# DLRM tower: the dots in four steps of 16 groups, the first layer one pick later, the split of pair 6 behind the last dots

### What does this kernel compute?

```python
e = jnp.stack([tbl_0[ids[:, 0]], ..., tbl_25[ids[:, 25]]], axis=1)      # 2048 x 26 x 128
combined = jnp.concatenate([dense[:, None, :], e], axis=1)              # 2048 x 27 x 128
inter = jnp.einsum('bfd,bgd->bfg', combined, combined)
z = inter[:, iu, ju]                                                    # 351 pairs f < g
h = jnp.concatenate([z, dense], axis=1)                                 # 2048 x 479
h = jnp.maximum(h @ W_top1 + b_top1, 0.0)                               # 512
h = jnp.maximum(h @ W_top2 + b_top2, 0.0)                               # 256
y = h @ W_top3                                                          # 2048 x 1
```

### Which lines change?

For pairs 0 to 6 the dots are done in four steps of 16 groups (64 samples) rather than eight steps of 8; the last pair keeps eight steps. Between the picks, the turns and the dots now have lists of their own: the turns stand behind picks 0, 1, 2, 3, 4, 5, 7 and 9, the dots behind 1, 3, 5 and 7 (in the last phase: turns 0, 1, 2, 3, 4, 5, 8, 9 and dots 0, 2, 4, 7). The first layer goes behind pick 6 (was 5) and the second behind pick 8 (was 7). In the list of works after the last phase, the split of pair 6's input goes from ahead of the last dots to behind them. `STEPS`, `H` and `GQ` become functions of the pair where they are used, and a copy out of a bank moves 16 groups.

```diff
--- before.py
+++ after.py
@@ -23,9 +23,10 @@
 Q = P // S
 TPP = 2
 CW = TPP * P
-STEPS = 8
+STEPS = 4
 H = STEPS // TPP
-GQ = TPP * Q // STEPS
+
+LAST_STEPS = 8
 TG = 4
 NK = (NF - 1) // 2
 ROW = NF - 1
@@ -42,8 +43,10 @@
 
 LOADS = [(0, 112), (112, 125)]
 
-SLOTS = [0, 1, 2, 3, 4, 6, 8, 9]
-SOON = [0, 0, 1, 2, 3, 4, 5, 7]
+SLOTS = [0, 1, 2, 3, 4, 5, 7, 9]
+SOON_TURNS = [0, 1, 2, 3, 4, 5, 8, 9]
+DOTS = [1, 3, 5, 7]
+SOON_DOTS = [0, 2, 4, 7]
 OH_HALVES = [(0, -(-OH // 2)), (-(-OH // 2), OH)]
 
 
@@ -94,15 +97,16 @@
     picks = [("pick", v, k) for k in picks_of(v)]
     turns = [("turn", v, tl, j) for tl in range(TPP) for j in range(len(groups_of(v)))]
     between = [[] for _ in range(OH)]
+    for k in range(len(SLOTS)):
+        between[SOON_TURNS[k] if last else SLOTS[k]].append(turns[k])
     for k in range(STEPS):
 
-        between[SLOTS[k]].append(turns[k])
-        between[SOON[k] if last else SLOTS[k]].append(("dots", u, k))
+        between[SOON_DOTS[k] if last else DOTS[k]].append(("dots", u, k))
     if u:
         between[4].append(("split", u - 1))
-        between[5].append(("mlp1", u - 1))
+        between[6].append(("mlp1", u - 1))
         if not last:
-            between[7].append(("mlp2", u - 1))
+            between[8].append(("mlp2", u - 1))
     if u >= 2:
         between[0].insert(0, ("weigh", u - 2))
         between[1].append(("mlp3", u - 2))
@@ -120,8 +124,8 @@
 
 def last_dots_and_perceptrons(pairs):
     u, v = pairs - 2, pairs - 1
-    return [("split", u)] + [("dots", v, k) for k in range(STEPS)] + [
-        ("mlp2", u - 1), ("mlp1", u), ("weigh", u - 1), ("mlp3", u - 1), ("mlp2", u), ("split", v), ("weigh", u),
+    return [("dots", v, k) for k in range(LAST_STEPS)] + [
+        ("split", u), ("mlp2", u - 1), ("mlp1", u), ("weigh", u - 1), ("mlp3", u - 1), ("mlp2", u), ("split", v), ("weigh", u),
         ("mlp1", v), ("mlp3", u), ("mlp2", v), ("weigh", v), ("mlp3", v)]
 
 
@@ -225,6 +229,14 @@
         tables = [(high[k], low[k]) for k in range(OH + EXTRA)]
         raws = [arrived[0:VP, k] for k in range(OH + EXTRA)]
         ids_extra = [h12[:, EXTRA * v:EXTRA * (v + 1)].rearrange("p k n -> p (k n)").bitcast(I32) for v in range(EARLY)]
+
+        def steps_of(u):
+            return LAST_STEPS if u == NP - 1 else STEPS
+
+        def moved_by(t):
+
+            u, tl = divmod(t, TPP)
+            return (u * STEPS + (tl + 1) * steps_of(u) // TPP) // 2
 
         ZR = NF * ROW + 1
         zd = z_dram.rearrange("r s q -> (r s q)")[0:2 * ZR * P].rearrange("(i r s q) -> i r s q", i=2, s=S, q=Q)
@@ -301,8 +313,8 @@
 
             def store_z(t):
 
-                sp.wait_ge(dots_moved[0], (t + 1) * (H // 2))
-                sp.wait_ge(dots_moved[1], (t + 1) * (H // 2))
+                sp.wait_ge(dots_moved[0], moved_by(t))
+                sp.wait_ge(dots_moved[1], moved_by(t))
 
                 if t >= 2:
                     sp.wait_ge(zt_loaded[t % 2], (t // 2) * 16 * (KT + 1))
@@ -415,8 +427,10 @@
 
             def dots(u, k):
 
-                if k % H == 0:
-                    pe.wait_ge(tp_moved, last_of[u, k // H] + 1)
+                half = steps_of(u) // TPP
+                fours = TPP * Q // steps_of(u)
+                if k % half == 0:
+                    pe.wait_ge(tp_moved, last_of[u, k // half] + 1)
                 if k == 0:
                     pe.wait_ge(dense_moved, u + 1)
 
@@ -426,15 +440,15 @@
                 if u * STEPS + k >= DG:
 
                     pe.wait_ge(dots_moved[k % 2], (u * STEPS + k - DG) // 2 + 1)
-                for q in range(GQ if u == NP - 1 else 0):
+                for q in range(fours if u == NP - 1 else 0):
                     for h in range(S // TWO):
-                        first = (k * GQ + q) * S + h * TWO
+                        first = (k * fours + q) * S + h * TWO
                         two = xt[:, u % 2, first:first + TWO, :].rearrange("p s f -> p (s f)")
                         mm = nc.tensor.matmul(ps_g[S // TWO * COLS * h:S // TWO * COLS * h + TWO * NF, k % DG,
                                                    q * TWO * NF:(q + 1) * TWO * NF], two, two, start=True, stop=True)
-                for q in range(GQ if u < NP - 1 else 0):
+                for q in range(fours if u < NP - 1 else 0):
                     for s in range(S):
-                        one = xt[:, u % 2, (k * GQ + q) * S + s, :]
+                        one = xt[:, u % 2, (k * fours + q) * S + s, :]
                         mm = nc.tensor.matmul(ps_g[COLS * s:COLS * s + NF, k % DG, q * NF:(q + 1) * NF], one, one,
                                               start=True, stop=True)
                 mm.then_inc(dots_ready, 1)
@@ -543,23 +557,24 @@
             def move_dots(u, k):
 
                 act.wait_ge(dots_ready, u * STEPS + k + 1)
-                tl, g = divmod(k, H)
+                fours = TPP * Q // steps_of(u)
+                tl, g = divmod(k, steps_of(u) // TPP)
                 t = u * TPP + tl
                 if u == NP - 1:
-                    nc.scalar.copy(zs_two[:, tl, :, :, g * GQ:(g + 1) * GQ].rearrange("p i g q -> p (i g) q"),
-                                   ps_g[:, k % DG, 0:GQ * TWO * NF].rearrange("p (q r) -> p r q", q=GQ)).then_inc(dots_moved[0], 1)
+                    nc.scalar.copy(zs_two[:, tl, :, :, g * fours:(g + 1) * fours].rearrange("p i g q -> p (i g) q"),
+                                   ps_g[:, k % DG, 0:fours * TWO * NF].rearrange("p (q r) -> p r q", q=fours)).then_inc(dots_moved[0], 1)
                     return
                 if g == 0 and t >= 2:
 
                     act.wait_ge(z_stored[t % 2], (t // 2) * 16 * S)
-                nc.scalar.copy(zs[:, t % 2, :, g * GQ:(g + 1) * GQ],
-                               ps_g[:, k % DG, 0:GQ * NF].rearrange("p (q g) -> p g q", q=GQ)).then_inc(dots_moved[0], 1)
+                nc.scalar.copy(zs[:, t % 2, :, g * fours:(g + 1) * fours],
+                               ps_g[:, k % DG, 0:fours * NF].rearrange("p (q g) -> p g q", q=fours)).then_inc(dots_moved[0], 1)
 
             def store_last_z():
                 t = TILES - 1
 
-                act.wait_ge(dots_moved[0], (t + 1) * (H // 2))
-                act.wait_ge(dots_moved[1], (t + 1) * (H // 2))
+                act.wait_ge(dots_moved[0], moved_by(t))
+                act.wait_ge(dots_moved[1], moved_by(t))
                 act.wait_ge(zt_loaded[t % 2], (t // 2) * 16 * (KT + 1))
                 for s in range(TWO, S):
                     act.dma_start(zd[t % 2, 0:NF * ROW, s].rearrange("(f g) q -> f g q", f=NF), z_of_sample(t, s))\
@@ -603,7 +618,7 @@
             for work in program:
                 if work[0] in serve and not (work[0] == "dots" and work[2] % 2):
                     serve[work[0]](*work[1:])
-                if work == ("dots", NP - 1, STEPS - 1):
+                if work == ("dots", NP - 1, LAST_STEPS - 1):
                     store_last_z()
 
         @block.vector
@@ -637,18 +652,19 @@
             def move_dots(u, k):
 
                 dve.wait_ge(dots_ready, u * STEPS + k + 1)
-                tl, g = divmod(k, H)
+                fours = TPP * Q // steps_of(u)
+                tl, g = divmod(k, steps_of(u) // TPP)
                 t = u * TPP + tl
                 if u == NP - 1:
-                    nc.vector.tensor_copy(zs_two[:, tl, :, :, g * GQ:(g + 1) * GQ].rearrange("p i g q -> p (i g) q"),
-                                          ps_g[:, k % DG, 0:GQ * TWO * NF].rearrange("p (q r) -> p r q", q=GQ))\
+                    nc.vector.tensor_copy(zs_two[:, tl, :, :, g * fours:(g + 1) * fours].rearrange("p i g q -> p (i g) q"),
+                                          ps_g[:, k % DG, 0:fours * TWO * NF].rearrange("p (q r) -> p r q", q=fours))\
                         .then_inc(dots_moved[1], 1)
                     return
                 if g == 1 and t >= 2:
 
                     dve.wait_ge(z_stored[t % 2], (t // 2) * 16 * S)
-                nc.vector.tensor_copy(zs[:, t % 2, :, g * GQ:(g + 1) * GQ],
-                                      ps_g[:, k % DG, 0:GQ * NF].rearrange("p (q g) -> p g q", q=GQ))\
+                nc.vector.tensor_copy(zs[:, t % 2, :, g * fours:(g + 1) * fours],
+                                      ps_g[:, k % DG, 0:fours * NF].rearrange("p (q g) -> p g q", q=fours))\
                     .then_inc(dots_moved[1], 1)
 
             def split_w1():
```

### What does the profiler show before the change?

The page is one execution under the profiler, slowest core; times in us unless marked ns, Lnnn a source line. Parts: engine busy times, 40 slices in busy tenths (PEclk is TensorE's granted clock), DMA queues, the critical chain, the costliest instruction groups (busy, mean ns, idle before and its releaser), DMA issues.

```text
span 386.8 us, 13779 instructions
## 1 busy us (share of the span) xinstructions
PE 344.7 (89%) x5960; PEld 313.4 (81%) x5960; DVE 259.1 (67%) x767; ACT 145.2 (38%) x259; POOL 240.6 (62%) x258
## 2 busy tenths in 40 slices
PE   0667778997999999999999999999999999996996
PEld 0655667986899898989899988989898888986884
DVE  3799998888785577756784588567775577453120
ACT  2445442335243344334433354334433442331232
POOL 3777776777777677776777677767777677000000
PEclk9999999999899999999999999999999999998999
DMA  8999535164535253623553163525362344021500
GB/s 235 295 272 283 132 124 150 53 161 115 129 83 147 74 146 93 161 73 123 112 140 96 56 164 96 136 74 149 89 162 69 123 109 99 28 39 32 83 20 0
DMA packets 67541, 45.71 MB, mean 118 GB/s; under 512 B 52031, under 2 KB 59215, under 8 KB 67482
## 3 DMA queue, kind: packets, MB, share of 16 engines
q1 hardware_dynamic: 54156, 16.05, 19.2%
q0 software_dynamic: 8016, 16.33, 15.1%
q10 hardware_dynamic: 5310, 12.45, 9.9%
HBM read 39.05 MB, written 5.76 MB: 116 GB/s over the span
## 4 chain that ended last, share of the span: by engine, by line
PE 73%; DVE 14%; issue 5%; DMA 3%; ACT 2%; SPq 1%; ACTq 1%; DVEq 0%
PE ps_t L399 35%; PE ps_m L459 12%; PE ps_g L438 12%; DVE onehot L627 11%; PE ps_m L472 6%; PE ps_t L413 6%; DMA ids_b<-in_ids_rows 2%; PE ps_g L433 1%; PE ps_m L480 1%; DMA z_scratch<-zs 1%; DVE zt_lo L683 1%; ACT xt L529 1%; ACTq L565 1%; SPq L310 1%; SPq L323 1%
## 5 line engine op out<-in xcount | busy, mean ns | idle before, releaser
L374 POOL DMA_INDIRECT x<-in_tbl,idx x248 | 238.6, 962 | 88.5 <-issue 71.9
L627 DVE TENSOR_SCALAR onehot<-ids_b,row_id 125x256 fp32r<-125x256 int32 x640 | 198.5, 380 | 85.5 <-PE ps_t L399 80.0
L399 PE MATMUL ps_t<-onehot,table_lo 125*128 125x256 f32 x640 | 165.6, 297 | 26.5 <-DVE table_lo L635 12.2
L399 PE MATMUL ps_t<-onehot,table_hi 125*128 125x256 f32 x640 | 156.8, 283 | 0.0
L399 PEld LDWEIGHTS ps_t<-onehot,table_lo 125*128 125x128 f32 x640 | 122.0, 191 | 35.6 <-issue 18.8
L399 PEld LDWEIGHTS ps_t<-onehot,table_hi 125*128 125x128 f32 x640 | 122.6, 192 | 0.1
L529 ACT COPY xt<-ps_t 128x256 f32<-128x256 f32 x84 | 56.9, 678 | 145.3 <-PE ps_t L399 144.3
L438 PEld LDWEIGHTS ps_g<-xt 128*27 128x27 f32 x3584 | 42.6, 105 | 17.3 <-issue 14.9
L438 PE MATMUL ps_g<-xt 128*27 128x27 f32 x3584 | 53.2, 193 | 3.7 <-issue 1.3
L540 ACT COPY xt<-ps_t 128x512 f32<-128x512 f32 (+1 forms) x64 | 46.5, 727 | 0.2 <-PE ps_t L413 0.2
L413 PE MATMUL ps_t<-ident,x 128*128 128x128 f32 x248 | 38.1, 275 | 0.0
(11 more groups left out here) (50 smaller groups left out, 207.9 us busy)
## 6 DMA issues: line engine op xcount, KB each, us to landing
ids_b<-in_ids_rows ACTq DMA_DIRECT2D x16, 640.0 KB, 6.1
arrived<-in_tbl SPq DMA_DIRECT2D x12, 448.0 KB
z_scratch<-zs SPq DMA_DIRECT2D x56, 87.8 KB
x<-in_tbl,idx POOLq DMA_INDIRECT x248
arrived<-z_scratch SPq DMA_DIRECT2D x32, 58.5 KB
dn<-in_dense_cols ACTq DMA_DIRECT2D x8, 128.0 KB, 2.2
arrived<-z_scratch SPq DMA_DIRECT2D x15, 52.0 KB
arrived<-in_w_pairs SPq DMA_DIRECT2D x1, 702.0 KB
```

Source lines behind the costliest of these rows:

```text
L374: pool.indirect_dma_start(x[:, n % XR, i, :], None, table, bass.IndirectOffsetOnAxis(ap=idx[:, v * TPP + tl, f:f + 1], axis=0))\
L399: mm = nc.tensor.matmul(ps_t[:, n % 2, 0:CW], tables[k][part][:, c * D:(c + 1) * D], onehot[0:VP, c, :], start=(c == 0 and part == 1), sto ...
L627: last = nc.vector.tensor_scalar(onehot[0:VP, c, :], ids_k, row_id[0:VP, c:c + 1], None, ALU.is_equal)
```

### How fast was the old version?

| | kernel before |
|---|---|
| median of 3 runs | 387.46 us (387.42 to 389.02) |
| the profiled execution | 388.62 us, span 386.8 us |
| TensorE matmul busy | 344.7 us (89%) |
| VectorE busy | 259.1 us (67%) |
| GpSimd busy | 240.6 us (62%) |
| ScalarE busy | 145.2 us (38%) |
| chain that ended last | PE 73%, DVE 14%, issue 5%, DMA 3% |

### What happened to the run time?

The kernel now needs 2.8% more time.

| | before | after |
|---|---|---|
| median | 387.61 us (387.42 to 389.02, 4 runs) | 399.32 us (395.48 to 400.79, 4 runs) |
| ratio, 95% interval | | 1.028 (1.020 to 1.036): slower |
| profiled execution, span | 386.8 us | 399.0 us |
| TensorE matmul busy | 344.7 us | 345.9 us |

A forecast was written before the change was run, and what follows sets the result against it. TensorE was taken to set the pace mid-kernel, a phase being the sum of its picks, turns, dots and layers. Terms of -5.4, +8.3 and -5.2 us sum to -2.3 us: 385.2 us, range 381.5 to 390.0.

The forecast's parts named there:

- merged dots: Dots in the seven phases: 27 new merges of two steps into one, each saving some 0.2 us; -5.4 us.
- pauses: 26 slots with a turn alone, too short to hide ScalarE's copy of the pick before: 0.32 us each, +8.3 us.
- the tail: Kernel's end: with pair 6's split behind the last dots, all 256 matmuls run at the first rate; -5.2 us.
- stay just inside: Turn-only slots: VectorE's one-hots just fit inside, which adds risk on the slow side; no size given.
- The rival in the prediction: Dots: 128 matmuls interrupted as often as two of 64, merging saves nothing; 390.6 us; chance of slower 0.23.

### Why was the prediction wrong?

The forecast was 385.2 us, range 381.5 to 390.0, from three terms: -5.4 us for merged dots, +8.3 us for pauses, -5.2 us for the tail. The kernel took 399.32 us against 387.61, a ratio of 1.028 (1.020 to 1.036).

**The main cause is the merge of the dots, worth 20 us.** With only the dots put back to eight steps of 8 groups, one behind each turn, and all else of the change kept, the kernel took 379.13 us. The rest of the change is a gain of 9 us beside the kernel before on the same chip (388.21 us). With the steps of 8 in pairs at the places of the merged ones the kernel took 397.47 us, so it is where the dots stand, and not how large a step's copy is. These last two kernels ran on one chip and differ in nothing but the places of the steps: 18.3 us.

The 20 us have two main parts, by the profiled executions with and without the merge (399.0 and 377.1 us): turns 12.7 us more, dots of pairs 0 to 6 6.0 us more, and 2.3 us more in picks, of which 1.5 us is one pick at half clock behind the longest gap. (A wait for a one-hot, 1.67 us in one execution and 2.55 us in the other, counts in the dots without the merge and in the turns with it; apart from it the turns grew by 10.2 us and the dots by 7.7.)

**Step that failed: the term for merged dots, 27 merges that were to save some 0.2 us each, -5.4 us.** By the profiled executions of the kernels before and after, the dots of pairs 0 to 6 went from 56.0 to 60.9 us, +4.9 us: 10.3 of the 14.1 us between forecast and measurement. Both sides of the term were mis-sized. Two separate steps were put at 2.1 us, from one short and one long step; their mean in the kernel before is 2.00 us, a wait of 2.30 us for a one-hot included. The merged step was put at 1.87 us, from the one place in the kernel before where two steps stand back to back. That was a lucky execution: with only the split moved, the same place took 3.60 us from its start to the next pick, and with all of the change but the merge 2.84 us, where the kernel before took 1.91. Over the 28 merged steps the mean was 2.18 us, against 1.96 us for two separate ones in the kernel without the merge; without the four long gaps (6.6 us) it would be 1.94 us. So the merge saves nothing where it runs well, and it lost 6.6 us in four places.

What makes the gaps is shown in part. A run of dots has 128 matmul and 128 load records and takes some 1.7 us where it isn't stopped. Together they are nearly one packet of the instruction queue (47 packets for 11,920 matmul and load records). The four stops are 4608, 1536 and 1536 records apart, whole multiples of 256, though that puts them at different places in their runs, and each ended 1.2 to 1.5 us behind the end of such a packet. In the kernel without the merge and in the kernel before, where the dots stand in runs of 64 with other work between, no wait for an issue in them was over 0.2 us. The length alone doesn't make a gap: 24 of the 28 runs had none of this kind. With four fifths of the bytes of the ids' loads left out from pair 2 on, the gaps came to 4.8 us instead of 7.7 and the kernel to 397.91 us, within the spread of the kernel after; other kernels with the merged order and the whole traffic had between 4.0 and 9.8 us of gaps, so what sets their length stays open. That TensorE stands for want of instructions is read from the packets' times and from the grid of 256 records; no run changed the supply itself. The Trainium skill's page "Runtime: NRT & Kernel Launch", section "Instruction fetch mechanics", has blocks of 16 KiB with 256 instructions, which agrees with the 47 packets of 0.77 MB; it calls the cost of crossing a block mostly hidden, and here the trace decides otherwise for runs of the 128x27 kind, 0.9 to 3.0 us at four of them.

**The pauses were seen and sized nearly right, but only half understood.** Predicted were 26 pauses of 0.32 us, 8.3 us, because a turn is too short to hide ScalarE's copy of the pick before it. There are 26 more turn-only slots than before. In 24 of them the next pick starts 0.92 us or a little more behind the turn's start instead of 0.53: 9.4 us. Of the other two, one has a small matmul of the last layer behind the turn and takes 0.53 us, and one holds a wait for a one-hot of 2.55 us, which stood in a dots step before (2.30 us) and makes up the rest of the 11.9 us by which the turns grew. The cause named, ScalarE's copy, is one of two. With three banks for picks and turns the pause went and the kernel still took 398.87 us (397.43 without the longest of its four executions): TensorE then waited for VectorE's one-hot, and a slot took 2.91 us as before. With half of the one-hots left out and two banks it took 393.33 us with the pause in place; with three banks as well 383.44 us, a slot at 2.33 us. The prediction's sentence that the one-hots "stay just inside" such a slot was right, and it was the warning that removing one wait wouldn't pay.

**The tail was right.** Predicted were -5.2 us from the split of pair 6's input behind the last pair's dots: the last pair's dots took 6.5 us instead of 11.8, and with the split moved alone the kernel took 382.72 us against 388.21. The 96 matmul records in 4.20 us in the kernel before ran at a granted clock of 0.59 of full speed behind the 3.50 us stall, so that stall cost more than its own length.

**Not priced:** first layer a pick later, and turns moved. Between the kernel with the tail alone and the one with all but the merge lie 3.6 us (382.72 and 379.13). In their profiled executions first layers take 0.4 us less, dots of pairs 0 to 6 1.3 us less and picks 1.1 us less; 0.8 of the 1.3 us are the two steps back to back in the last phase (3.60 and 2.84 us), which weren't moved. Which part of the move gives what wasn't separated.

**The rival in the prediction was too mild.** It let merging save nothing because a run of 128 is interrupted as often as two of 64, at 390.6 us, but had no term for a loss in it. A longer uninterrupted run was only ever credited with fewer interruptions.

### What carries over to other kernels?

Work that is spread between longer works does two jobs: it hides the copies and the preparation of its neighbours, and it spaces out short instructions. Before merging it, count the slots that are left without it, and price them with the pace of every engine that feeds or empties them, since two waits of the same length hide each other and removing one gives little. A run of very short instructions is to be compared with how many arrive in one fetch, and a mean over many places is worth more than the one place where it happened to run well.

### What did the runs show of the hardware?

- TensorE stopped inside unbroken runs of 128 matmul records of 27 columns: gaps of 0.92, 1.43, 1.23 and 3.04 us, at the third dots of a pair each time, and in the kernel with steps of 8 in pairs at the same places (1.11, 1.44, 1.28 and 2.22 us). In both kernels the four places are 4608, 1536 and 1536 of TensorE's records apart, multiples of 256.
- The same two dots steps back to back, at the same place of the program, took 1.91, 2.84 and 3.60 us in three executions (the kernel before, the kernel without the merge, the kernel before with the split moved), with waits of 0.2 to 0.3 us between parts of the run.
- Behind the stall of 3.04 us TensorE was granted 1.2 GHz for 3.4 us (0.53 of full speed in the window), and a pick took 3.43 us for 1.98. In the kernel before the granted clock was 0.59 in the 4.21 us behind the 3.50 us stall. The Trainium skill, page "TensorE: Matmul & The Clock Gate", section "What's actually happening", has two levels, with activity releasing the lower one; these rows agree.
- Executions of the kernel with three banks for picks and turns took 395.0, 397.4 and 400.3 us, and their mean granted clocks go with it: 0.996, 0.987 and 0.983. Which follows from which isn't shown. The kernel without the merge had 1.0 in all four and spread over 2.4 us.
